# Row blocks finished on VectorE straight from PSUM, and the second layer's early products with values as weights and 512 byte columns moving

## The edit

GpSimd's five operations for each block and its `part` sum are gone. `finish` now runs on VectorE: it copies the 8 columns of denominators out of PSUM, adds the fill for rows without neighbours to x in 8 operations of 128 x 128, and adds each tile's sums straight from PSUM, times the inverse denominator, in 8 more. The normalisation steps of a block come 4 to 6 units earlier in the next block. `add_near` has the values as weights (128 x 128, f16) and moves 512 byte columns, 8 matmuls for a unit where there were 32; its sums are transposed, so they are scaled, given the bias and written to a scratch in DRAM for each block, and read back into the freed byte buffers for the last stage. There VectorE does the scaling and adds this part, where ScalarE did the scaling.

```diff
...
+        partT = a8[:, :, :].rearrange("p b w -> p (b w)").bitcast(F32)[:, 0:NCK * 512].rearrange(
+            "p (c w) -> p c w", c=NCK)
...
-        def near(t):
-            return bank[:, 6 + t // CH, t % CH * D:(t % CH + 1) * D]
+        def near(half):
+            return bank[:, 6 + half, :]
...
                 def partial(i):
 
                     act.wait_ge(direct_done, DIRECT_TO[(i + 1) * UB - 1])
-                    act.wait_ge(fin, i * FIN)
                     act.wait_ge(scaled, 5)
-                    for k in range(2):
-                        nc.scalar.activation(part[:, k * CH:(k + 1) * CH, :],
-                                             bank[:, 6 + k, :].rearrange("p (t d) -> p t d", d=D), ACT.Copy,
+                    if i == 1:
+                        act.wait_ge(b_in, 16)
+                    else:
+                        act.wait_ge(part_kept, 16 * (i - 1))
+                    act.sem_inc(act_step, 1)
+                    for half in range(2):
+                        nc.scalar.activation(part[:, half, :], near(half), ACT.Identity, bias=bcol[:, 0:1],
                                              scale=unscale[:, 0:1]).then_inc(part_out, 1)
...
                     act.wait_ge(shifted, i + 1)
-                    act.wait_ge(fin, i * FIN + 4)
+                    if i:
+                        act.wait_ge(turned, i * 2)
+                    act.sem_inc(act_step, 1)
                     for t in range(TB):
                         nc.scalar.activation(tmp[:, t, :], xin[:, t, :], ACT.Relu, bias=shift[:, t:t + 1],
...
                         if pos == 2 + LEAD and i > 1:
                             partial(i - 1)
+                        if pos == 4 + LEAD:
+                            root(i - 1)
+                        if pos == 6 + LEAD:
+                            norm(i - 1)
                         if pos == 9 + LEAD:
-                            root(i - 1)
+                            copy(i - 1)
                         if pos == 11 + LEAD:
-                            norm(i - 1)
-                        if pos == 13 + LEAD:
-                            copy(i - 1)
-                        if pos == 15 + LEAD:
                             heads(i - 1)
                 partial(NB - 1)
                 root(NB - 1)
                 norm(NB - 1)
                 copy(NB - 1)
                 heads(NB - 1)
...
                 for r in range(2):
-                    for c in range(NCK + 2):
-                        if c < NCK:
-                            act.wait_ge(moved, r * NCK + c + 1)
-                            if r:
-                                act.wait_ge(flipped, c + 1)
-                            nc.scalar.activation(oT[:, c, :], chunk(c), ACT.Identity, bias=bcol[:, 0:1],
-                                                 scale=unscale[:, 0:1]).then_inc(go, 1)
-                        if c >= 2:
-                            act.wait_ge(summed, r * NCK + c - 1)
-                            act.dma_start(ot[1 - r][:, c - 2], rows[:, c - 2, :, :]).then_inc(stored, 16)
+                    for c in range(NCK):
+                        act.wait_ge(summed, r * NCK + c + 1)
+                        act.dma_start(ot[1 - r][:, c], rows[:, c, :, :]).then_inc(stored, 16)
...
-                def finish(i):
-                    pool.wait_ge(weighed, (i + 1) * WEIGH)
...
+                for i in range(NB):
                     if i + 2 < NB:
                         pool.wait_ge(masks_ready, 2 * UB * (i + 1))
                         pool.sem_inc(pool_step, 1)
                         pool.dma_start(rise[:, i % 2, :], flat[(i + 2) * WB:(i + 3) * WB].partition_broadcast(P)
...
-                        pool.wait_ge(turned, i * 2)
-                    nc.gpsimd.tensor_tensor(tmp[:, :, :], num[:, :, 0:D],
-                                            inv[:, :].unsqueeze(2).to_broadcast([P, TB, D]), ALU.mult).then_inc(fin, 1)
-                    if i:
-                        pool.wait_ge(x_out, i * 16)
-                    nc.gpsimd.tensor_tensor(fill[:, :, :], mean_h[:, :].unsqueeze(1).to_broadcast([P, TB, D]),
-                                            alone[:, :].unsqueeze(2).to_broadcast([P, TB, D]),
-                                            ALU.mult).then_inc(fin, 1)
-                    pool.wait_ge(fin, i * FIN + 2)
-                    nc.gpsimd.tensor_tensor(tmp[:, :, :], tmp[:, :, :], fill[:, :, :], ALU.add).then_inc(fin, 1)
-                    pool.wait_ge(fin, i * FIN + 3)
-                    pool.wait_ge(x_in, (i + 1) * 16)
-                    nc.gpsimd.tensor_tensor(xin[:, :, :], tmp[:, :, :], xin[:, :, :], ALU.add).then_inc(fin, 1)
-                    pool.wait_ge(fin, i * FIN + 4)
-                    if i:
-                        pool.wait_ge(part_out, i * 2)
-                    nc.gpsimd.tensor_tensor(fill[:, :, :], xin[:, :, :], part[:, :, :], ALU.add).then_inc(fin, 1)
                     pool.wait_ge(fin, (i + 1) * FIN)
                     pool.sem_inc(pool_step, 1)
-                    pool.dma_start(x1t[i], fill[:, :, :]).then_inc(x_out, 16)
-
...
-                for i in range(NB):
-                    finish(i)
+                    pool.dma_start(x1t[i], xin[:, :, :]).then_inc(x_out, 16)
+                    if i:
+                        pool.wait_ge(part_out, 2 * i)
+                        pool.sem_inc(pool_step, 1)
+                        pool.dma_start(part_row[i], part[:, :, :]).then_inc(part_kept, 16)
                     if i + 1 < NB:
                         fetch(i + 1)
...
+                    if s:
+                        pool.wait_ge(part_kept, 16 * (NB - 1))
+                        pool.wait_ge(direct_done, NDIRECT)
+                        pool.wait_ge(checked, NDIRECT)
+                        for b in range(KEPT):
+                            pool.wait_ge(a8_out[b], 16 * max(STORED_TO[n] for n in range(b, NU, KEPT)))
+                    first = 0 if s else 1
+                    pool.sem_inc(pool_step, 1)
+                    pool.dma_start(partT[:, 2 * first:NCK, :].rearrange("p (i k) w -> p i k w", k=2),
+                                   part_row[H * s + first:H * s + H].rearrange("i d k w -> d i k w")
+                                   ).then_inc(part_in, 16)
...
-                def drain(i):
+                def finish(i):
                     dve.wait_ge(masks_used, (i + 1) * UB)
-                    if i:
-                        dve.wait_ge(fin, (i - 1) * FIN + 2)
-                    for k in range(3):
-                        many = min(PART, TB - k * PART)
-                        nc.vector.tensor_copy(num[:, k * PART:k * PART + many, :].rearrange("p t d -> p (t d)"),
-                                              bank[:, 3 * (i % 2) + k, 0:many * D1]).then_inc(drained, 1)
-                    dve.wait_ge(drained, 3 * (i + 1))
-                    nc.vector.tensor_scalar(alone[:, :], num[:, :, D], 0.0, None, ALU.is_equal).then_inc(weighed, 1)
-                    dve.wait_ge(weighed, i * WEIGH + 1)
-                    nc.vector.tensor_tensor(den[:, :], num[:, :, D], alone[:, :], ALU.add).then_inc(weighed, 1)
+                    side3 = 3 * (i % 2)
+                    nc.vector.tensor_copy(den[:, 0:2 * PART].rearrange("p (k q) -> p k q", k=2),
+                                          bank[:, side3:side3 + 2, 0:PART * D1].rearrange("p k (q d) -> p k q d", d=D1)
+                                          [:, :, :, D]).then_inc(weighed, 1)
+                    nc.vector.tensor_copy(den[:, 2 * PART:TB],
+                                          bank[:, side3 + 2, 0:(TB - 2 * PART) * D1].rearrange("p (q d) -> p q d", d=D1)
+                                          [:, :, D]).then_inc(weighed, 1)
                     dve.wait_ge(weighed, i * WEIGH + 2)
+                    nc.vector.tensor_scalar(alone[:, :], den[:, :], 0.0, None, ALU.is_equal).then_inc(weighed, 1)
+                    dve.wait_ge(weighed, i * WEIGH + 3)
+                    nc.vector.tensor_tensor(den[:, :], den[:, :], alone[:, :], ALU.add).then_inc(weighed, 1)
+                    dve.wait_ge(weighed, i * WEIGH + 4)
                     nc.vector.reciprocal(inv[:, :], den[:, :]).then_inc(weighed, 1)
+                    dve.wait_ge(x_in, (i + 1) * 16)
+                    for t in range(TB):
+                        nc.vector.scalar_tensor_tensor(out=xin[:, t, :], in0=mean_h[:, :], scalar=alone[:, t:t + 1],
+                                                       in1=xin[:, t, :], op0=ALU.mult, op1=ALU.add).then_inc(fin, 1)
+                    dve.wait_ge(weighed, (i + 1) * WEIGH)
+                    for t in range(TB):
+                        dve.wait_ge(fin, i * FIN + t + 1)
+                        nc.vector.scalar_tensor_tensor(out=xin[:, t, :], in0=acc(i, t)[:, 0:D], scalar=inv[:, t:t + 1],
+                                                       in1=xin[:, t, :], op0=ALU.mult, op1=ALU.add).then_inc(fin, 1)
 
```

(111 more changed lines are left out.)

1 line of the change is left out of this document (removed).

## The computation

```python
# x: 8192 x 128, adj: 8192 x 8192 of 0 and 1
h = relu(layernorm(x))
e = leaky_relu(h @ a[:128] + (h @ a[128:]).T, 0.01)
x = x + softmax(where(adj > 0, e, -9e15), axis=1) @ h
h = relu(layernorm(x))
x = x + ((adj == 1) @ (h @ w1) + (adj == 2) @ (h @ w2) + (adj == 3) @ (h @ w3)) + bias
```

## Where the time went without the edit

| | |
|---|---|
| median of 3 runs | 1370.11 us (1369.02 to 1370.15) |
| profiled execution, its time | 1370.87 us |
| its span | 1369.1 us |
| TensorE busy / VectorE / ScalarE / GpSimd | 1251.7 / 963.4 / 593.2 / 164.9 us |
| moved by DMA | 371.76 MB, mean 272 GB/s |

### Its profile

The page is one execution under the profiler, slowest core; times in us unless marked ns, Lnnn a source line. Parts: engine busy times, 40 slices in busy tenths (PEclk is TensorE's granted clock), DMA queues, the critical chain, the costliest instruction groups (busy, mean ns, idle before and its releaser), DMA issues.

```text
span 1369.1 us, 38872 instructions
## 1 busy us (share of the span) xinstructions
PE 1251.7 (91%) x17489; PEld 1109.6 (81%) x17489; DVE 963.4 (70%) x1208; ACT 593.2 (43%) x526; POOL 164.9 (12%) x108
## 2 busy tenths in 40 slices
PE   3817997799899899899989998999999999999997
PEld 3807997799899899899989998999999955444443
DVE  4358978788987987987797779777977636462421
ACT  4646665666576276447344832473346011000001
POOL 2341004003100400400040004000400040000000
PEclk9999999899999999999999999999999999999999
DMA  7107999999999789958966866686665064764312
GB/s 237 71 32 307 418 419 419 415 419 419 376 378 420 294 323 420 384 196 325 396 270 217 357 276 263 216 357 253 239 209 225 2 219 150 250 257 174 133 62 63
DMA packets 89594, 371.76 MB, mean 272 GB/s; under 512 B 8448, under 2 KB 24896, under 8 KB 56656
## 3 DMA queue, kind: packets, MB, share of 16 engines
q1 hardware_dynamic: 76656, 349.24, 65.1%
q0 software_dynamic: 4320, 15.80, 3.4%
q10 hardware_dynamic: 8448, 4.20, 1.1%
HBM read 323.03 MB, written 46.17 MB: 270 GB/s over the span
## 4 chain that ended last, share of the span: by engine, by line
PE 55%; DVE 2%; issue 1%; ACT 0%; DVEq 0%
PE fp_bank L1317 18%; PE fp_bank L1289 10%; PE fp_bank L1269 8%; PE fp_bank L1267 8%; PE fp_bank L1271 8%; DVE fp_both L1106 1%; PE fp_bank L1307 1%; DVE fp_seen L1115 1%; PE fp_bank L1343 0%; PE fp_bank L1299 0%; ACT fs_ef L1023 0%; DVE fs_ef L1244 0%; DVEq L1103 0%; DVE top_bad L1247 0%
## 5 line engine op out<-in xcount | busy, mean ns | idle before, releaser
L1106 DVE SCALAR_TENSOR_TENSOR fp_both<-fs_rise,fs_ranks,fp_a 128x1024 f32<-128x1024 f32 x512 | 687.7, 1387 | 177.0 <-issue 161.5
L1267 PE MATMUL fp_bank<-fs_ef,fp_both 128*128 128x129 f16 x4096 | 729.3, 222 | 67.9 <-DVE fp_both L1106 67.7
L1269 PE MATMUL fp_bank<-fs_ef,fp_both 128*128 128x129 f16 x4096 | 729.7, 225 | 0.0
L1271 PE MATMUL fp_bank<-fs_ef,fp_both 128*128 128x129 f16 x4096 | 729.0, 221 | 0.0
L957 ACT ACTIVATE fp_a<-fs_adj 128x2048 fp8e4<-128x2048 int32 x256 | 477.7, 1906 | 148.2 <-DMA fs_adj<-in_adjG 109.9
L1267 PEld LDWEIGHTS fp_bank<-fs_ef,fp_both 128*128 128x128 f16 x4096 | 402.4, 98 | 71.7 <-issue 71.6
L1271 PEld LDWEIGHTS fp_bank<-fs_ef,fp_both 128*128 128x128 f16 x4096 | 413.4, 101 | 0.0
L1269 PEld LDWEIGHTS fp_bank<-fs_ef,fp_both 128*128 128x128 f16 x4096 | 404.8, 99 | 0.1
L1289 PE MATMUL fp_bank<-fp_vw,fp_a 128*128 128x128 f16 x3584 | 218.3, 219 | 0.0
L1289 PEld LDWEIGHTS fp_bank<-fp_vw,fp_a 128*128 128x128 fp8e4 x3584 | 205.1, 98 | 0.1
L1317 PE MATMUL fp_bank<-fs_adj,fp_vw 128*128 128x512 fp8e4 x832 | 183.2, 379 | 0.0
(11 more groups left out here) (102 smaller groups left out, 536.4 us busy)
## 6 DMA issues: line engine op xcount, KB each, us to landing
fs_adj<-in_adjG SPq DMA_DIRECT2D x256, 1024.0 KB, 13.6
a_scratch<-fp_a SPq DMA_DIRECT2D x144, 256.0 KB, 15.6
fs_adj<-a_scratch SPq DMA_DIRECT2D x52, 512.0 KB, 5.4
fp_both<-a_scratch SPq DMA_DIRECT2D x20, 512.0 KB, 6.2
f_h<-in_x SPq DMA_DIRECT2D x8, 512.0 KB, 7.2
fp_xin<-in_x POOLq DMA_DIRECT2D x8, 512.0 KB, 8.5
x_scratch<-fp_fill POOLq DMA_DIRECT2D x8, 512.0 KB, 7.5
fs_ef<-x_scratch POOLq DMA_DIRECT2D x2, 2048.0 KB, 18.0
```

The costliest lines, as they stand in the source:

```text
L1106: nc.vector.scalar_tensor_tensor(out=both[:, n % MASKS, jj, :, :].rearrange("p w k -> p (w k)").bitcast(F32), in0=rise[:, i % 2, :], scala ...
L1267: nc.tensor.matmul(acc(i, t), hi, ef[:, j, 0, :], start=fresh, stop=False, skip_group_check=True)
L1269: nc.tensor.matmul(acc(i, t), hi, ef[:, j, 1, :], start=False, stop=False, skip_group_check=True)
L1271: last = nc.tensor.matmul(acc(i, t), lo, ef[:, j, 0, :], start=False, stop=False, skip_group_check=True)
```

## Timing with the edit

New time over old: 0.9714, so faster.

The kernel after takes 1330.98 us (median of 4 runs, 1329.13 to 1332.83) against 1370.13 us for the kernel before beside it: a ratio of 0.9714, 95% interval 0.9701 to 0.9726, 39 us faster. The profiled spans are 1327.4 and 1369.1 us, 41.7 us apart.

What follows compares the result with a forecast made beforehand. The prediction took TensorE to bound the kernel from about 300 us on, and DMA from 120 to 270 us. Gains of 16 + 7 + 3 = 26 us gave 1344 us, with 1331 to 1359 us in 8 cases of 10.

Steps and rivals of the forecast that it cites:

- TensorE bounds the kernel from about 300 us on: TensorE busy for all but 26 us of 270 to 1000 us and all of 1000 to 1180; DMA bounds 120 to 270.
- Of the 26 us some 16 should go: Block boundaries, 270 to 1000 us: taking GpSimd out removes some 16 of TensorE's 26 us idle.
- The cost of the rows on VectorE: Each block: 16 operations of 128 x 128 at 0.2 to 0.28 us, 5 us in place of a 2 us drain.
- wait about 1 us for masks behind them at every boundary: Block boundaries: TensorE has about 8 us of ready masks against 7.5 to 10 us of VectorE work, waits about 1 us.
- The boundaries in the part that DMA bounds give nothing: Block boundaries between 120 and 270 us, where DMA bounds at 418 GB/s: no gain.
- a wait that I had feared for every boundary: Rival: VectorE waits at position 5 for ScalarE's root, stalls more than GpSimd cost; about 1378 us, chance of slower 0.03.
- The shape of the direct products, 7 us: Direct products: a unit's 8 wide matmuls take 1.73 us against 1.79 us for 32; 7 us over 112 units.
- At the last boundary ... should shrink by about 3 us: Last boundary: rows come earlier, so TensorE's 4.1 us wait before its transposes shrinks by about 3 us.
- VectorE has room in the last stage: Last stage stays bound by TensorE: VectorE needs about 1.5 us a chunk, TensorE 3.9 us.

## Afterwards

### Why the prediction was right in its direction and too small

**The main cause.** While GpSimd made the rows of a block, VectorE's masks for TensorE took up to 6.08 us a pair and not 2.47. TensorE ran out of masks there, for 3.8 to 7.4 us in each of blocks 2 to 6 (blocks are counted from 0), and in each of these five its clock halved. With GpSimd's five operations cut to 8 columns and nothing else of the change, the kernel before took 1332.67 us against 1369.76; with five like them put back into the kernel after, writing what nobody reads, it took 1378.29 us against 1330.98. That is 37 us of the 39 gained, and 47 us lost again. Of the 41.7 us between the two profiled spans, 26.4 are idle time of TensorE and 11.8 its clock.

**That TensorE bounds the kernel from about 300 us on and loses time only at the block boundaries** was right: the kernel after has no idle TensorE from 570 to 1000 us.

**"Of the 26 us some 16 should go"**, said of TensorE's idle time between 270 and 1000 us, was too low: 22 of the 26 us went. The 16 did not follow from its own terms either: with about 1 us left at each of the five or six boundaries it would have been 20 or 21. The cost of the rows on VectorE was well put, 5 us forecast and 4.9 us measured. I expected TensorE to wait about 1 us for masks behind them at every boundary. By the lengths in the rows, VectorE needs some 9.9 us from the start of a block to the masks of unit 3 (one pair, the rows, one pair), and 0.7 us more for each direct unit's check. TensorE has three units of 2.7 us, 8.1 us, and ahead of unit 3 (they are counted from 0) also the direct products, 1.7 us each: one of them in blocks 2 and 3, two or more in blocks 4 to 7. The waits for masks at the start of a block fit that: at most 0.2 us in block 2, 0.8 us in block 3 and none in blocks 4 to 7. The 3.0 us that TensorE does stand still in block 2 are another wait, for ScalarE's scaling of the direct sums of block 1, which comes behind conversions at DMA's pace; with the normalisation steps at their old units it is gone.

**The clock had no term in the sum, and this is the step that failed.** The table of the kernel before showed 0.95 to 0.99 in its stretches, and I read it without asking what it stood behind. The sum priced TensorE's waits at their own length alone. The stretches of the kernel before round the wait at the start of block 4:

```profile
574.00:578.00 4.00, 0.79 (x14) 0.61 (x11) 4.00 (x2) 0.00 (x0) 3.92 (x2) 1.00 1.00 407
578.00:585.00 7.00, 4.78 (x45) 4.81 (x46) 7.00 (x6) 0.00 (x0) 1.95 (x2) 0.52 1.02 422
585.00:590.00 5.00, 5.00 (x90) 5.00 (x88) 3.54 (x4) 0.00 (x0) 0.00 (x0) 0.99 0.13 46
```

TensorE is busy for 0.79 of 4 us. The clock falls to 0.52 at 578, and TensorE then works 4.78 us at that clock. Over blocks 1 to 7 the kernel before works 30.9 us at half clock, the kernel after 7.3 us. Half of the difference, 11.8 us, is what the clock gave. Five halts of 10 to 12 us put into the kernel after, with no other engine's arithmetic changed, brought the same picture, 58.0 us of idle time and 10.2 us of clock. The Trainium skill has it in "TensorE: Matmul & The Clock Gate", "What's actually happening": the slow clock is the default state and activity releases it. The rows agree: TensorE comes back from the wait shown here, and from each of the five halts, at half clock. Not every shorter wait costs clock: with GpSimd's operations put back, 6.9 us of waits in block 4, the longest 4.3 us, left it at 1.00. What decides between the two stays open.

**"The boundaries in the part that DMA bounds give nothing"** was too low as well: in block 1, which lies in that part, idle time went from 15.9 to 12.7 us and the clock's cost fell by 2.7 us, 5.9 us together. GpSimd is not all of it: with its operations cut the block got 2.4 us shorter, in the kernel after 6.7 us. What is left there is in part a wait that I had feared for every boundary, and that would have made the kernel slower than before: VectorE reaches its normalisation steps earlier and has to wait for ScalarE's square root. VectorE in the kernel after:

```profile
223.31 2.48 DVE L1095 SCALAR_TENSOR_TENSOR fp_both<-fs_rise,fs_ranks,fp_a 128x1024 f32<-128x1024 f32 x2
233.12 0.20 DVE L1157 RECIPROCAL fp_rstd<-fp_std 128x8 f32<-128x8 f32 x1 [7.33 <-ACT fp_std L977]
233.35 0.17 DVE L1159 SCALAR_TENSOR_TENSOR fp_shift<-fp_mv,fp_rstd 128x8 f32<-128x8 f32 x1
```

It waits 7.33 us for ScalarE's root, which stands behind ScalarE's conversion of unit 9 of the block (counted from 0), and the units then come only at DMA's pace. It happens once. The kernel before with GpSimd's operations cut has the same wait, 11.1 us long, and so has the kernel after with the steps at their old places, 9.1 us. Elsewhere ScalarE is far enough ahead.

**The shape of the direct products, 7 us** for 8 matmuls of 512 byte columns a unit in place of 32 of 128 value columns, was right: with the old shape alone put back the kernel took 1337.97 us, 7.0 us more.

**"At the last boundary ... should shrink by about 3 us"**, said of a wait of TensorE ahead of its transposes after block 7, rested on a row that I had put in the wrong place. The wait of 4.1 us for the transposes is in block 1 of the kernel before:

```profile
257.62 1.11 PE L1299 MATMUL fp_bank<-top_ident,fp_tmp 128*128 128x128 f32 x4 [4.13 <-ACT fp_tmp L978]
```

At the end there was no such wait, and the kernel after is 3.1 us slower there. TensorE waits for the first scaled chunk of the last stage, to transpose it. VectorE now scales the chunks, which ScalarE did before, and it comes to the first only behind its checks of the bytes. TensorE, then VectorE, of the kernel after:

```profile
1106.56 1.89 PE L1328 MATMUL fp_bank<-fp_both,fp_vw 128*128 128x512 fp8e4 x8
1111.12 0.66 PE L1354 MATMUL fp_bank<-top_ident,fs_ef 128*128 128x128 f32 x4 [2.67 <-DVE fs_ef L1249]
```

```profile
1105.40 5.00 DVE L1115 SCALAR_TENSOR_TENSOR fp_seen<-fp_both,fp_seen 128x1024 int32<-128x1024 int32 x4
1110.32 1.40 DVE L1249 SCALAR_TENSOR_TENSOR fs_ef<-fp_bank,fp_unscale,fp_a 128x512 f32<-128x512 f32 x2
```

The checks end at 1110.4 and TensorE's transposes start at 1111.12, after 2.67 us idle. I had said that VectorE has room in the last stage, from its 1.5 us a chunk against TensorE's 3.9 us; on average it has, but not at the first chunk.

The sum forecast was 16 (idle) + 7 (shape) + 3 (end) = 26 us. Measured it is 26.4 (idle) + 11.8 (clock) + 6.5 (shape) - 3.1 (end) = 41.6 us of the 41.7 us between the spans, and 1330.98 us lies just under the range of 1331 to 1359 us. Without the clock the gain would have been 29.8 us, close to the forecast, but partly by luck: the idle term was 10.4 us too low and the end 6.1 us too high.

### What to carry to other kernels

When an engine that feeds the bottleneck shows instructions of the same shape at two durations, look at what the other engines run in the long ones before moving work by its busy time: here 4.9 us of work on VectorE was far cheaper than 13 us on GpSimd, which seemed idle and free. Price a stall of TensorE at its own length and the work behind it at half clock, about a fifth more in the five long halts and over a third more in the short ones of the kernel before (15.5 us of clock on 42.9 us idle); some waits of up to 4.3 us cost no clock at all. Before giving a wait a place in a sum, look up when it happened.

### What the runs showed of the hardware that I had not expected

- How hard GpSimd and VectorE hold each other up, and how unevenly: a 128 x 8 operation of VectorE went from 0.17 to 2.17 us, the length of the GpSimd operation beside it, and 8 statistics operations stayed at 1.63 us.
- Small transfers were not short here. Ten of 0.5 KB, issued by GpSimd's queue, took 5.2 us each in the median, 2.3 to 6.0 us; the same transfer ahead of the blocks took 2.2 us. Two of them in a row, while DMA moved 418 GB/s in the halt of block 4, held TensorE for some 12 us there, 57.2 us in all five blocks.
